# Last stage of a fused attention and feed-forward kernel: maxima ahead of the product, a doubled 64-column chunk, down products one step later

## Chip, cores, metric

One core of a Trainium2 chip runs one program. The metric is the device time of one execution in microseconds; for the kernel before, the median of the runs is 1047.38.

## The reference

Four layers run over x of shape (4, 1024, 256), each added to x: a cross attention, a feed-forward layer with routed low-rank experts, a second cross attention, and a gated feed-forward layer whose inputs and weights are quantised to a 4-bit grid with one scale for every 16 values. Only the last one matters here:

```python
def fp4_quant_dequant(x):
    xb = x.reshape(shape[:-1] + (shape[-1] // 16, 16))
    scale = jnp.maximum(jnp.max(jnp.abs(xb), axis=-1, keepdims=True) / 6.0, 1e-12)
    q = _GRID[jnp.searchsorted(_MID, jnp.abs(xb / scale))] * jnp.sign(xb / scale) * scale

gate, y = fp4_linear(x, w_gate), fp4_linear(x, w_up)      # 256 -> 704 each
x = x + fp4_linear(silu(gate) * y, w_down)                # 704 -> 256
```

`fp4_linear` quantises both of its operands. In the last layer x is the layer-normalised input.

## The kernel before

The 4096 rows of x make 32 tiles of 128 rows, and x stays on the chip in `X` from the first stage to the last. Four stages (a to d) follow one another, each a block with a barrier behind it. A stage runs a software pipeline over the tiles: each engine has a `step(i)` that issues its part for several tiles at once, and semaphores tie the engines together. Within an engine, instructions run in the order in which `step` issues them.

Stage b also prepares the weights of stage d: they are loaded, quantised, transposed by TensorE, and split into a high and a low part (`wgu`, `wd`), so that an fp32 product is three fast products: high times high, low times high, high times low (`split_product`, L116). `moves` (L795) lists the transposes; GpSimd writes the low parts (L918).

Stage d (from L1657) is the quantised feed-forward layer. A tile t goes through it like this, where i is the step:

- ScalarE writes the normalised tile into the last 256 of the 960 columns of `q_in` (`layernorm`, L1287). The first 704 columns take the hidden values of a tile four before it, so that one pass quantises both: quantisation step i handles the input of tile i + 4 and the hidden values of tile i - 1.
- The quantisation is a relay of engines. VectorE takes the block maxima, the scale and its reciprocal (`scales`, L1297 to L1306); GpSimd divides (`divided`, L1313, into `q_v`); ScalarE takes the enlarged absolute value (`enlarged`, L1319); VectorE rounds with two operations (`rounded`, L1326 and L1331, into `q_grid`); GpSimd multiplies by the scale again (`rescaled`, L1341, into `q_out`). `q_v`, `q_scale` and `q_out` have two buffers: the scale of step i (L1302) waits until the rescale of step i - 2 is done with its buffer.
- TensorE transposes the input (L1752); ScalarE and VectorE split it into a high and a low part (L1805, `low_x` L1689); TensorE makes the 18 gate and up products (L1763); ScalarE takes silu (L1812); VectorE multiplies (`product`, L1711), into `q_in`.
- After quantisation TensorE transposes the 704 hidden values in six chunks, five of 128 columns and a last one of 64 (`hidden`, L1771); ScalarE and VectorE split them (L1818 and L1821, `low_h` L1697 and L1700); TensorE makes six times three down products (`down`, L1779); VectorE adds the result to `X` (`residual`, L1705), and SP stores the tile.

VectorE's step i is: `rounded(i-2)`, `product(i-1)`, `low_x(i)`, `scales(i)`, `low_h(i-4)`, `residual(i-5)`. TensorE's is: hidden transposes of tile i - 4, gate and up products of tile i, input transposes of tile i + 1, down products of tile i - 4. GpSimd's is `rescaled(i-2)`, then `divided(i)`. The steps run from -1 to 36; those from 6 to 25 are a hardware loop of two steps a turn.

## Time and profile before

| | |
|---|---|
| runs without a profile | median 1047.38 us, lowest 1046.83 us |
| the profiled execution | 1041.3 us |
| its span, first to last instruction | 1039.5 us |
| mean granted TensorE clock | 0.952 of full speed |
| busy share: TensorE, VectorE, ScalarE, GpSimd | 90%, 76%, 53%, 35% |
| last stage | from about 780 us to the end |

The profile shows one execution; times are counted from its first instruction. PE is TensorE, DVE VectorE, ACT ScalarE, POOL GpSimd, SP SyncE; PEq and SPq are the queues that issue. A timeline row gives start and duration in us, engine, line, operation, output<-inputs, and, where the engine stood idle ahead of it, for how long and what released it. Instructions of one engine overlap a little, so the distance from start to start is what an instruction takes of the engine. 128x960 means 128 partitions by 960 columns. A granted clock of 1.00 is 2.4 GHz, of 0.50 1.2 GHz.

### The profile page before, as it was taken

The page shows a single profiled execution, that of the slowest core. Times are in us where ns is not written, and L with a number is a line of the kernel's source. Part 1 is how long each engine was busy: PE and PEld are TensorE (multiplying, and loading weights), DVE is VectorE, ACT ScalarE, POOL GpSimd, SP SyncE. Part 2 cuts the span into 40 slices and gives each one's busy share as a digit, 9 for nine tenths or more (in the row PEclk, how much of TensorE's full clock was granted, in tenths as well). Part 3 has the DMA queues.
Part 4 walks back from the last instruction along what each step waited for, and adds up shares of the span by engine and source line. Part 5 has one row for each costly group of instructions (what it writes and reads, how often), then busy time and mean ns, then how long its engine had stood idle before and what let it go on. Part 6 is the DMA issues. An engine that isn't in the chain of part 4 may idle for free. (4 is left out here: it accounts for less than half of the span.)

```text
span 1039.5 us, 21163 instructions
## 1 busy us (share of the span) xinstructions
PE 933.5 (90%) x6150; PEld 844.4 (81%) x6150; DVE 794.8 (76%) x1570; ACT 546.3 (53%) x1861; POOL 362.5 (35%) x307
## 2 busy tenths in 40 slices
PE   7959999886999978674889999999986899999997
PEld 5849999785999976663679999999975788888886
DVE  0867888665777765999867777777777999999985
ACT  3439888545888852223344554555552444444432
POOL 1423333451333334676311001001023545454542
PEclk9979999998999998987989999999997999999999
DMA  9320000000000004000000000000000000000000
GB/s 300 91 50 1 1 0 0 1 2 0 2 0 0 1 8 147 0 0 6 7 1 0 0 0 0 0 0 0 0 2 0 6 21 15 20 15 20 15 21 31
DMA packets 30036, 20.38 MB, mean 20 GB/s; under 512 B 15036, under 2 KB 28716, under 8 KB 29996
## 3 DMA queue, kind: packets, MB, share of 16 engines
q1 hardware_dynamic: 29996, 19.89, 6.6%
q8 instruction: 20, 0.33, 0.1%
q14 instruction: 20, 0.16, 0.1%
HBM read 15.37 MB, written 4.19 MB: 19 GB/s over the span
## 5 line engine op out<-in xcount | busy, mean ns | idle before, releaser
L713 ACT ACTIVATE sx<-sx,mn 128x77 f32<-128x77 f32 x512 | 176.5, 353 | 24.7 <-DVE mn L606 24.7
L668 POOL TENSOR_TENSOR pn<-sx,rs 128x1232 f32<-128x1232 f32 x32 | 72.1, 2253 | 126.6 <-DVE rs L613 126.6
L713 ACT ACTIVATION_READ_ACCUMULATOR sx<-sx,mn 128x1 f32 x512 | 99.1, 194 | 0.0
L1377 POOL TENSOR_TENSOR X<-X,crow 128x256 f32 (+1 forms) x32 | 23.5, 733 | 204.9 <-DVE xn L192 204.9
L1341 POOL TENSOR_TENSOR q_out<-q_grid,q_scale 128x960 f32<-128x960 f32 (+2 forms) x37 | 59.4, 1606 | 82.9 <-DVE q_grid L1331 73.2
L120 PE MATMUL d_ps_g<-wgu_high,xqT_high 128*128 128x512 f32 (+1 forms) x192 | 77.1, 401 | 11.8 <-DVE xqT_low L1689 11.8
L1313 POOL TENSOR_TENSOR q_v<-q_in,q_inv 128x960 f32<-128x960 f32 (+2 forms) x37 | 61.6, 1664 | 54.3 <-DVE q_inv L1306 54.3
L549 PE MATMUL a_ps_y<-VO_high,pT_high 128*128 (+1 forms) x320 | 79.9, 290 | 0.6 <-ACT pT_high L703 0.6
L120 PE MATMUL a_ps_s<-M_high,xnT_high 128*128 (+2 forms) x192 | 72.9, 380 | 6.3 <-DVE xnT_low L578 6.3
L549 PE MATMUL a_ps_y<-VO_low,pT_high 128*128 (+1 forms) x320 | 77.3, 281 | 0.0
L1448 PE MATMUL c_ps_o<-VB,c_pT 128*128 (+4 forms) x640 | 74.2, 272 | 0.0
L1448 PEld LDWEIGHTS c_ps_o<-VB,c_pT 128*128 128x128 f32 (+1 forms) x640 | 74.0, 192 | 0.0
L121 PE MATMUL d_ps_g<-wgu_low,xqT_high 128*128 128x512 f32 (+1 forms) x192 | 73.5, 383 | 0.0
L122 PE MATMUL d_ps_g<-wgu_high,xqT_low 128*128 128x512 f32 (+1 forms) x192 | 73.5, 383 | 0.0
L595 DVE SCALAR_TENSOR_TENSOR sx<-a_ps_s,bias_a 128x462 f32<-128x462 f32 (+1 forms) x96 | 55.8, 582 | 21.8 <-PE a_ps_s L122 19.3
L1493 ACT ACTIVATE c_xnT<-c_ps_x 128x256 f32<-128x256 f32 x32 | 12.3, 384 | 110.4 <-PE c_ps_x L1396 110.4
L121 PE MATMUL a_ps_s<-M_low,xnT_high 128*128 (+2 forms) x192 | 70.1, 365 | 0.0
L122 PE MATMUL a_ps_s<-M_high,xnT_low 128*128 (+2 forms) x192 | 69.8, 364 | 0.0
L1812 ACT ACTIVATE sg<-d_ps_g 128x704 f32<-128x704 f32 x32 | 24.3, 760 | 83.0 <-PE d_ps_g L122 83.0
L586 DVE TENSOR_TENSOR pT_low<-a_ps_p,pT_high 128x512 fp32r<-128x512 f32 (+2 forms) x128 | 56.0, 480 | 7.8 <-ACT pT_high L703 7.5
L549 PEld LDWEIGHTS a_ps_y<-VO_high,pT_high 128*128 128x128 f32 x320 | 60.7, 190 | 1.3 <-issue 0.8
L120 PE MATMUL d_ps_y<-wd_high,hqT_high 128*128 128x256 f32 x192 | 60.4, 315 | 0.6 <-DVE X L1705 0.6
(219 smaller groups left out, 2857.5 us busy)
## 6 DMA issues: line engine op xcount, KB each, us to landing
X<-in_x SPq DMA_DIRECT2D x4, 1024.0 KB, 8.8
out<-X SPq DMA_DIRECT2D x32, 128.0 KB, 1.7
wnat<-in_ffn_gu SPq DMA_DIRECT2D x1, 1408.0 KB, 7.6
mask<-in_mask_a SPq DMA_DIRECT2D x4, 308.0 KB, 6.1
mask<-in_mask_c SPq DMA_DIRECT2D x4, 308.0 KB, 6.2
WkT<-in_L_WkT SPq DMA_DIRECT2D x2, 512.0 KB, 5.0
WvT<-in_L_WvT SPq DMA_DIRECT2D x2, 512.0 KB, 6.9
Wq<-in_L_Wq SPq DMA_DIRECT2D x1, 1024.0 KB, 9.9
```

What stands on the lines that cost most here:

```text
L120: nc.tensor.matmul(out, lh, rh, start=first, stop=False, **kw)
L121: nc.tensor.matmul(out, lh, rl, start=False, stop=False, **kw)
L122: return nc.tensor.matmul(out, ll, rh, start=False, stop=last, **kw)
L549: mm = nc.tensor.matmul(ps_y[:, 0:D], left[0:KROWS[c], c, :], right[0:KROWS[c], c, b, :], start=(part == 0 and c == 0 and n == 0), stop=(p ...
L586: op = nc.vector.tensor_tensor(low, ps, high, ALU.subtract)
L595: nc.vector.scalar_tensor_tensor(out=by_head(sx[:, u, h0 * NK:h1 * NK]), in0=by_head(bank_cols(ps_s, h0, h1)), scalar=-1.0, in1=bias_a[:, ...
L668: nc.gpsimd.tensor_tensor(by_head(pn[:]), by_head(sx[:, u, :]), rs[:].unsqueeze(2).to_broadcast([P, H, NK]), ALU.mult).then_inc(norm_done, 1)
L713: op = nc.scalar.activation(s, s, ACT.Exp, bias=mn[:, k:k + 1], scale=-1.0, accum_out=sm[:, k:k + 1])
L1313: nc.gpsimd.tensor_tensor(blocks(span(i, v[u][:])), blocks(span(i, qin[u][:])), spread(span(i, inv[u][:])), ALU.mult).then_inc(v_done, 1)
L1341: nc.gpsimd.tensor_tensor(blocks(span(i, qout[u][:])), blocks(span(i, grid[:])), spread(span(i, scale[u][:])), ALU.mult).then_inc(q_done, 1)
L1448: mm = nc.tensor.matmul(ps_o[:, h0 * VW:(h1 + 1) * VW], pT[0:KROWS[c], c, :], VB[0:KROWS[c], c, b, 0:(h1 + 1 - h0) * VW], start=(c == 0), ...
L1812: nc.scalar.activation(sg[:], gate, ACT.Silu).then_inc(silu_done, 1)
```

## The change

There are four parts.

1. VectorE's order in a step is now `rounded(i-2)`, `block_maxima(i)`, `low_h(i-4)`, `reciprocals(i)`, `product(i)`, `low_x(i+1)`, `residual(i-5)`. `scales` is split into its maxima and the rest. Product and low part of x belong to the step of their tile's gate and up products, one step earlier than before.
2. The 64-column chunk of the hidden values is the first one, no longer the last. ScalarE copies its 64 columns beside themselves (`repeated`), at the end of its step, so that its transpose has 128 rows: the values twice. On the other side, rows 64 to 127 of the first chunk of the high weights hold the low weights, put there by a transfer in stage b. One product then gives high times high plus high times low, and two products of 128 rows take the place of three of 64.
3. High and low parts of the hidden values are written by one instruction for all 768 columns, no longer by two.
4. The down products of a tile are issued one step later, and the residual takes the product of its own step.

```diff
+def hidden_rows(c):
+    return slice(0, HALF) if c == 0 else slice(HALF + (c - 1) * P, HALF + c * P)
...
-            moves += [([dn[:, r, c * P:c * P + FROWS[c]] for r in range(DC)], [w[0:FROWS[c], c, :] for w in wd])
+            moves += [([dn[:, r, hidden_rows(c)] for r in range(DC)], [w[0:HALF if c == 0 else P, c, :] for w in wd])
...
-                    sp.wait_ge(ld_vb, 16 * len(places))
+                    sp.wait_ge(low_done, NGU + 1)
+                    sp.dma_start(wd[0][HALF:P, 0, :].bitcast(FP32), wd[1][0:HALF, 0, :].bitcast(FP32)).then_inc(ld_vb, 16)
+                    sp.wait_ge(ld_vb, 16 * (len(places) + 1))
...
+        def repeated(act, i, u):
+            act.wait_ge(q_done, count(i))
+            nc.scalar.activation(qout[u][:, 0:HALF], qout[u][:, HALF:P], ACT.Copy).then_inc(twice_done, 1)
...
-                        dve.wait_ge(hT_out, 2 * t + 2)
+                        dve.wait_ge(hT_out, t + 1)
...
-                        nc.vector.tensor_tensor(qin[u][:, 0:F], upper, sg[:], ALU.mult).then_inc(h_done, 1)
+                        nc.vector.tensor_tensor(qin[1 - u][:, 0:F], upper, sg[:], ALU.mult).then_inc(h_done, 1)
...
-                        if valid(i - 1):
-                            product(i - 1, u)
-                        if valid(i):
-                            low_x(i)
                         if has(i):
-                            scales(dve, i, u)
+                            block_maxima(dve, i, u)
                         if valid(i - 4):
                             low_h(i - 4, u)
+                        if has(i):
+                            reciprocals(dve, i, u)
+                        if valid(i):
+                            product(i, u)
+                        if valid(i + 1):
+                            low_x(i + 1)
                         if valid(i - 5):
                             residual(i - 5)
...
-                        pe.wait_ge(q_done, count(t + 1))
+                        pe.wait_ge(twice_done, t + 1)
...
-                        for c in range(FC):
-                            mm = split_product(nc, ps_y[:, 0:D], [h[0:FROWS[c], c, :] for h in hqT[u]],
-                                               [w[0:FROWS[c], c, :] for w in wd], c == 0, c == FC - 1)
+                        for n, h in enumerate(hqT[u]):
+                            nc.tensor.matmul(ps_y[:, 0:D], h[:, 0, :], wd[0][:, 0, :], start=(n == 0), stop=False)
+                        for c in range(1, FC):
+                            mm = split_product(nc, ps_y[:, 0:D], [h[:, c, :] for h in hqT[u]], [w[:, c, :] for w in wd],
+                                               False, c == FC - 1)
...
+                        if valid(i - 5) and (not ending or i == T):
+                            down(i - 5, 1 - u)
                         if ending and valid(i - 3):
                             hidden(i - 3, u)
-                        if valid(i - 4):
+                        if ending and valid(i - 4):
                             down(i - 4, u)
...
+                        if valid(i - 3):
+                            repeated(act, i - 2, u)
```

The instructions of VectorE in one step of the last stage, right behind the loop (step 27), before. L1326 and L1331 are `rounded`, L1711 `product`, L1689 `low_x`, L1297 to L1306 `scales`, L1697 and L1700 `low_h`, L1705 `residual`.

```order
L1326 SCALAR_TENSOR_TENSOR q_v1<-q_big1,q_v1 128x960 [waits q_big_done]
L1331 SCALAR_TENSOR_TENSOR q_grid<-q_big1,q_v1 128x960 [waits q_out_done,q_sum_done]
L1711 TENSOR_TENSOR q_in1<-d_ps_g,sg 128x704 [waits q_v_done,d_silu_done]
L1689 TENSOR_TENSOR xqT_low<-d_ps_x,xqT_high 128x256 [waits d_gu_done,d_xT_out]
L1297 TENSOR_REDUCE q_amax<-q_in1 128x60 [waits d_xn_ready,d_h_done]
L1302 TENSOR_SCALAR q_scale1<-q_amax 128x60 [waits q_out_done,q_amax_done]
L1304 RECIPROCAL q_inv1<-q_scale1 128x60 [waits q_scale_done]
L1306 TENSOR_SCALAR q_inv1<-q_inv1 128x60 [waits q_inv_done]
L1697 TENSOR_TENSOR hqT1_low<-d_ps_h,hqT1_high 128x640 [waits d_y_done,d_hT_out]
L1700 TENSOR_TENSOR hqT1_low<-d_ps_h,hqT1_high 64x128
L1705 TENSOR_TENSOR X<-X,d_ps_y 128x256 [waits d_y_done]
```

And now, where L1340 and L1345 are `rounded`, L1307 `block_maxima`, L1718 `low_h`, L1316 to L1320 `reciprocals`, L1729 `product`, L1710 `low_x`, L1723 `residual`:

```order
L1340 SCALAR_TENSOR_TENSOR q_v1<-q_big1,q_v1 128x960 [waits q_big_done]
L1345 SCALAR_TENSOR_TENSOR q_grid<-q_big1,q_v1 128x960 [waits q_out_done,q_sum_done]
L1307 TENSOR_REDUCE q_amax<-q_in1 128x60 [waits d_xn_ready,d_h_done]
L1718 TENSOR_TENSOR hqT1_low<-d_ps_h,hqT1_high 128x768 [waits d_y_done,d_hT_out]
L1316 TENSOR_SCALAR q_scale1<-q_amax 128x60 [waits q_out_done,q_amax_done]
L1318 RECIPROCAL q_inv1<-q_scale1 128x60 [waits q_scale_done]
L1320 TENSOR_SCALAR q_inv1<-q_inv1 128x60 [waits q_inv_done]
L1729 TENSOR_TENSOR q_in0<-d_ps_g,sg 128x704 [waits q_v_done,d_silu_done]
L1710 TENSOR_TENSOR xqT_low<-d_ps_x,xqT_high 128x256 [waits d_gu_done,d_xT_out]
L1723 TENSOR_TENSOR X<-X,d_ps_y 128x256 [waits d_y_done]
```

Product and low part of x have moved from behind the rounding to behind the reciprocals, the low part of the hidden values is one instruction and stands ahead of the scale, and the product goes into the other buffer of `q_in`.

TensorE in the loop, from the input transposes into the down products, before:

```order
L1752 MATMUL d_ps_x<-ident,q_out1 128x128 [waits d_xT_low,q_out_done]
L1752 MATMUL d_ps_x<-ident,q_out1 128x128
L1775 REGISTER_ALU
L120 MATMUL d_ps_y<-wd_high,hqT0_high 128x256 [waits d_x_done,d_hT_low]
L121 MATMUL d_ps_y<-wd_low,hqT0_high 128x256
L122 MATMUL d_ps_y<-wd_high,hqT0_low 128x256
```

And now:

```order
L1772 MATMUL d_ps_x<-ident,q_out1 128x128 [waits d_xT_low,q_out_done]
L1772 MATMUL d_ps_x<-ident,q_out1 128x128
L1797 REGISTER_ALU [waits d_hT_low]
L1799 MATMUL d_ps_y<-wd_high,hqT1_high 128x256 [waits d_x_done]
L1799 MATMUL d_ps_y<-wd_high,hqT1_low 128x256
L126 MATMUL d_ps_y<-wd_high,hqT1_high 128x256
L127 MATMUL d_ps_y<-wd_low,hqT1_high 128x256
L128 MATMUL d_ps_y<-wd_high,hqT1_low 128x256
```

The down products read the other buffer of the hidden values (that of the tile before), and the first chunk takes two products, both with the high weights. The last chunk's three products of 64 rows, which ended the group, are gone.

ScalarE in the second step of the loop, from the hidden copy to the end of the step, before:

```order
L1817 REGISTER_ALU [waits d_hT_done]
L1818 ACTIVATE hqT1_high<-d_ps_h 128x640 [waits d_y_done]
L1821 ACTIVATE hqT1_high<-d_ps_h 64x128
L1319 ACTIVATE q_big0<-q_v0 128x960 [waits q_v_done]
L1812 ACTIVATE sg<-d_ps_g 128x704 [waits d_h_done,d_gu_done]
L1802 REGISTER_ALU
L1805 ACTIVATE xqT_high<-d_ps_x 128x256 [waits d_gu_done,d_xT_done]
L1287 ISA [waits q_v_done]
L1287 REGISTER_ALU
L1287 ACTIVATE q_in0<-X,shift,rstd 128x256
```

And now:

```order
L1841 REGISTER_ALU [waits d_hT_done]
L1842 ACTIVATE hqT1_high<-d_ps_h 128x768 [waits d_y_done]
L1333 ACTIVATE q_big0<-q_v0 128x960 [waits q_v_done]
L1836 ACTIVATE sg<-d_ps_g 128x704 [waits d_h_done,d_gu_done]
L1829 ACTIVATE xqT_high<-d_ps_x 128x256 [waits d_gu_done,d_xT_done]
L1297 ISA [waits q_v_done]
L1297 REGISTER_ALU
L1297 ACTIVATE q_in0<-X,shift,rstd 128x256
L1362 ACTIVATE q_out1<-q_out1 128x64 [waits q_out_done]
```

The hidden copy is one instruction, and the step ends with the copy of 64 columns of `q_out`, which waits for GpSimd's rescale.

## Rows read from the trace of the kernel before

**Rows 1.** Windows view: stretch, length, busy us (instructions) of PE, PEld, DVE, ACT, POOL, clock.

```profile
841.44:988.73 147.29, 147.29 (x881) 127.16 (x880) 143.74 (x221) 65.39 (x121) 73.23 (x40) 1.00 0.05 18
```

**Rows 2.** Timeline of VectorE, one step: start, duration, line, output<-inputs.

```profile
944.66 1.16 DVE L1331 SCALAR_TENSOR_TENSOR q_grid<-q_big,q_v 128x960 f32<-128x960 f32 x1
945.74 0.89 DVE L1711 TENSOR_TENSOR q_in<-d_ps_g,sg 128x704 f32<-128x704 f32 x1
946.54 0.41 DVE L1689 TENSOR_TENSOR xqT_low<-d_ps_x,xqT_high 128x256 fp32r<-128x256 f32 x1
946.87 1.14 DVE L1297 TENSOR_REDUCE q_amax<-q_in 128x60 f32<-128x960 f32 x1
948.05 0.19 DVE L1302 TENSOR_SCALAR q_scale<-q_amax 128x60 f32<-128x60 f32 x1
948.84 0.20 DVE L1306 TENSOR_SCALAR q_inv<-q_inv 128x60 f32<-128x60 f32 x1
950.31 1.65 DVE L1326 SCALAR_TENSOR_TENSOR q_v<-q_big,q_v 128x960 f32<-128x960 f32 x1
```

**Rows 3.** Timeline of GpSimd, the same step.

```profile
946.06 1.83 POOL L1341 TENSOR_TENSOR q_out<-q_grid,q_scale 128x960 f32<-128x960 f32 x1 [2.53 <-DVE q_grid L1331]
949.12 1.83 POOL L1313 TENSOR_TENSOR q_v<-q_in,q_inv 128x960 f32<-128x960 f32 x1 [1.23 <-DVE q_inv L1306]
```

**Rows 4.** Timeline of GpSimd and of VectorE, entry to the last stage.

```profile
781.26 0.62 POOL L1341 TENSOR_TENSOR q_out<-q_grid,q_scale 128x256 f32<-128x256 f32 x1 [1.63 <-DVE q_grid L1331]
781.99 0.17 DVE L1302 TENSOR_SCALAR q_scale<-q_amax 128x16 f32<-128x16 f32 x1 [0.48 <-POOL q_out L1341]
```

**Rows 5.** Timeline of TensorE, a step near the end.

```profile
997.67 0.88 PE L1771 MATMUL d_ps_h<-ident,q_out 128*128 128x128 f32 x6
...
1002.37 0.36 PE L120 MATMUL d_ps_y<-wd_high,hqT_high 128*128 128x256 f32 x1
...
1004.11 0.28 PE L122 MATMUL d_ps_y<-wd_high,hqT_low 128*128 128x256 f32 x1
...
1004.87 0.88 PE L1771 MATMUL d_ps_h<-ident,q_out 128*128 128x128 f32 x6
```

**Rows 6.** Timeline of ScalarE, the step of rows 2.

```profile
951.16 0.76 ACT L1812 ACTIVATE sg<-d_ps_g 128x704 f32<-128x704 f32 x1 [2.23 <-PE d_ps_g L122]
...
952.08 0.60 ACT L1287 ACTIVATE q_in<-X,shift,rstd 128x256 f32 x1
...
955.19 0.26 ACT L1821 ACTIVATE hqT_high<-d_ps_h 64x128 fp32r<-64x128 f32 x1
```

**Rows 7.** Timeline of VectorE, the first steps of the last stage.

```profile
782.49 0.18 DVE L1306 TENSOR_SCALAR q_inv<-q_inv 128x16 f32<-128x16 f32 x1
...
784.59 0.42 DVE L1689 TENSOR_TENSOR xqT_low<-d_ps_x,xqT_high 128x256 fp32r<-128x256 f32 x1
...
792.05 0.89 DVE L1711 TENSOR_TENSOR q_in<-d_ps_g,sg 128x704 f32<-128x704 f32 x1 [3.82 <-ACT sg L1812]
...
798.27 0.89 DVE L1711 TENSOR_TENSOR q_in<-d_ps_g,sg 128x704 f32<-128x704 f32 x1 [0.62 <-ACT sg L1812]
...
820.35 0.88 DVE L1711 TENSOR_TENSOR q_in<-d_ps_g,sg 128x704 f32<-128x704 f32 x1
```

**Rows 8.** Timeline of VectorE and TensorE, the drain.

```profile
1017.64 0.89 DVE L1711 TENSOR_TENSOR q_in<-d_ps_g,sg 128x704 f32<-128x704 f32 x1 [0.69 <-ACT sg L1812]
...
1030.33 0.87 PE L1771 MATMUL d_ps_h<-ident,q_out 128*128 128x128 f32 x6 [0.54 <-POOL q_out L1341]
...
1036.76 0.42 DVE L1705 TENSOR_TENSOR X<-X,d_ps_y 128x256 f32<-128x256 f32 x1 [2.76 <-PE d_ps_y L122]
```

**Rows 9.** SP's waits (total, times, longest) and the tile wd_low (durations in ns).

```profile
SPq L827 <- PEq L827: 11.2, 1, 11.2
...
L918 POOL TENSOR_TENSOR wd_low<-xn,wd_high x6: 722/733/739, 498.0 to 509.9; 128x256 fp32r<-128x256 f32 x5, 64x256 fp32r<-64x256 f32 x1
```

**Rows 10.** Windows view, gate and up products of tile 2.

```profile
799.55:805.25 5.70, 5.70 (x20) 4.70 (x20) 5.56 (x6) 0.34 (x1) 2.68 (x1) 0.70 0.00 0
```

More of the change, by code:

```diff
@@ L54 @@
 FC = -(-F // P)
-FROWS = [min(P, F - c * P) for c in range(FC)]
+HALF = F - (FC - 1) * P
+assert 2 * HALF == P
 GU = 2 * F // P
@@ L1243, in build @@
         pair = lambda name, n: [place(held_c, f"{name}{u}", [P, n]) for u in range(2)]
-        qin, v, big, qout = (pair("q_" + n, W) for n in ("in", "v", "big", "out"))
+        qin, v, big = (pair("q_" + n, W) for n in ("in", "v", "big"))
+        qout = pair("q_out", HALF + W)
         scale, inv = (pair("q_" + n, W // BLK) for n in ("scale", "inv"))
@@ L1248, in build @@
         rstd_done = folds["d"][2]
+        twice_done = sem("d_twice_done")
         shift_done, xn_ready, xT_done, xT_out, xT_low, gu_done, silu_done, h_done = (
@@ L1288, in layernorm, with block_maxima @@
                                  scale=rstd[:, bass.ds(t, 1)]).then_inc(xn_ready, 1)
-        def scales(dve, i, u):
+        def block_maxima(dve, i, u):
             n = count(i)
@@ L1295, in scales, with reciprocals @@
                 dve.wait_ge(xn_ready, i + AHEAD + 1)
-            m, s, r = (span(i, b[:]) for b in (amax, scale[u], inv[u]))
+            m = span(i, amax[:])
             nc.vector.tensor_reduce(m, blocks(span(i, qin[u][:])), AX.X, ALU.max, apply_absolute_value=True
                                     ).then_inc(amax_done, 1)
+        def reciprocals(dve, i, u):
+            n = count(i)
+            m, s, r = (span(i, b[:]) for b in (amax, scale[u], inv[u]))
             dve.wait_ge(amax_done, n)
@@ L1340, in rescaled @@
                 pool.wait_ge(xT_done, i + AHEAD - 1)
-            nc.gpsimd.tensor_tensor(blocks(span(i, qout[u][:])), blocks(span(i, grid[:])), spread(span(i, scale[u][:])),
+            nc.gpsimd.tensor_tensor(blocks(span(i, qout[u][:, HALF:])), blocks(span(i, grid[:])), spread(span(i, scale[u][:])),
                                     ALU.mult).then_inc(q_done, 1)
+        def repeated(act, i, u):
+            act.wait_ge(q_done, count(i))
+            nc.scalar.activation(qout[u][:, 0:HALF], qout[u][:, HALF:P], ACT.Copy).then_inc(twice_done, 1)
         def attention_c():
@@ L1625, in step @@
                             if is_tile(t, T):
-                                scales(dve, -4, 0)
-                                scales(dve, -3, 1)
+                                block_maxima(dve, -4, 0)
+                                reciprocals(dve, -4, 0)
+                                block_maxima(dve, -3, 1)
+                                reciprocals(dve, -3, 1)
                             if valid(t - 1):
@@ L1636, in step @@
                             if is_tile(t, T + 1):
-                                scales(dve, -2, 0)
+                                block_maxima(dve, -2, 0)
+                                reciprocals(dve, -2, 0)
                             if valid(t - 2):
@@ L1666, in build @@
             gate, upper = ps_g[:, 0:F], ps_g[:, F:2 * F]
-            FULL = sum(r == P for r in FROWS)
             FIRST, LO, HI, LAST = -1, BEHIND + 1, T - BEHIND - 1, T + BEHIND
```

13 lines of the change are left out of this document (4 added, 9 removed).

## Prediction

> **What bounds the kernel now.** I read the windows view first, then the timelines of VectorE, GpSimd and TensorE inside the last stage, then its first and last steps. The change leaves the stages ahead of the last one as they are, but for one transfer, so only the last quarter of the span, from about 782, is at stake.
>
> Twenty steps run from one L1331 at 841.44 to another at 988.73 [rows 1]: 147.29 / 20 = 7.36 us a step (221 VectorE instructions, 11 in a step). TensorE is busy for all of it, at a granted clock of 1.00, and VectorE for 143.74, so busy shares don't say which one decides. The starts on VectorE do [rows 2]. From L1331 (944.66) to L1302 (948.05) are 3.39 us; L1302 comes 0.04 after the end of L1297 (946.87 + 1.14), so VectorE's own work ended last there. But L1302 also waits for GpSimd's L1341, which starts 1.40 after L1331 and takes 1.83 [rows 3]; where GpSimd did end last, L1302 began 0.11 after its end (781.26 + 0.62, then 781.99) [rows 4]. So GpSimd's release falls at 1.40 + 1.83 + 0.10 = 3.33 us after L1331, only 0.06 ahead of VectorE's own work.
>
> From L1302 to L1306 are 0.79. Then GpSimd takes over: L1313 starts 0.28 after L1306 and ends at 950.95 [rows 3]. L1326 was issued at 950.31 and ended at 951.96, 1.01 after GpSimd's end; the same kind of operation on as many columns without GpSimd beside it, L1331, takes 1.16 [rows 2]. So L1326 stood still until GpSimd was through. From L1306 to the end of L1326 are 3.12, and some 0.05 more to the next L1331. Sum: 0.79 + 3.17 + 3.39 = 7.35, against 7.36 measured. The step is a chain through VectorE and GpSimd. TensorE's own need shows near the end, where nothing holds it: from one group of hidden transposes to the next are 1004.87 - 997.67 = 7.20 [rows 5].
>
> **The change part by part.**
>
> VectorE, first half. Between the second rounding operation and the scale operation there now stand the maxima and the merged low part, no longer product, low part of x and maxima. Start to start: 1.08 (L1331 to L1711), 1.06 for the maxima (1.14 less the 0.08 by which neighbours overlap), and the low part of 768 columns. Operations that read the same two kinds of memory took 0.41 for 256 columns (L1689) and 0.89 for 704 (L1711) [rows 2], so 0.96 for 768, start to start 0.88. Sum 3.02. GpSimd's release stays at 3.33: VectorE has 0.37 less to do and then waits 0.31, and the half shrinks from 3.39 to 3.33. Bounds: the release can't be later than 3.39, as L1302 didn't wait for it in these steps; if it came early enough not to matter, the half is 3.02. I take 3.33.
>
> VectorE, second half. From the last reciprocal step to the first rounding operation stand product (0.80 start to start), low part of x (0.33) and residual (0.33, as many columns), after 0.2: 1.66, where 1.47 stood (948.84 to 950.31). GpSimd's division ends 2.11 after that step's start as before, and the rounding operation again ends 1.01 later. Nothing gained, nothing lost.
>
> So a step loses 0.06. Over the 24 steps that run like this: -1.4 us.
>
> TensorE. The stretch from the first down product to the hidden transposes is 2.50 now (1002.37 to 1004.87); of it the 64-row group, from the last 128-row product (1004.11) to the transposes, is 0.76 [rows 5]. Two 128-row products at 0.12 (15 of them fill 1002.37 to 1004.11) and 0.12 to the transposes replace it, so about 2.10 to 2.20. TensorE's need falls from 7.20 to about 6.85. In the middle this only lengthens its wait for the low part of x, to about 0.45 a step.
>
> Product and low part of x now close a loop with TensorE inside one step: where that loop alone ran, L1711 to L1711 took 792.05 to 798.27, 6.22 us [rows 7]. That is below 7.30, so the product doesn't wait for silu. In it silu starts 4.2 after the low part of x has ended (946.54 + 0.41, then 951.16) [rows 2, 6], 4.0 of them the gate and up products.
>
> The down products a step later: residual now takes the product of its own step. From the end of the low part of x: gate and up 4.0, transposes 0.15, down products 2.15, 0.2 to VectorE, 6.5 us; residual is issued 7.2 after it. Covered, by 0.7.
>
> ScalarE gets a copy of 64 columns at the end of each step and waits there for GpSimd; behind it stands only the next hidden copy, whose transposes aren't done yet. Its price isn't in the trace; the nearest row is L1821, 0.26 [rows 6], and the merge of L1818 and L1821 gives 0.1 back. The hidden transposes wait for the copy: 4.2 to silu, 1.52 to the end of the layernorm operation (951.16 to 952.68), copy 0.26, 0.1, transposes 0.88 make 6.96, again under 7.30. So 0; from 0.6 for the copy on it would decide.
>
> The new transfer waits for the first of six low chunks, which GpSimd writes at 498.0, the last at 509.9; at the end of that block SP waited 11.2 us for the others [rows 9]. It lands behind that cover: 0. It would cost only what it lasted beyond those 11 us, once.
>
> The first steps. The low part of x for tile 0 stood behind the statistics and a rounding, at 784.59. Now it follows L1306, which starts at 782.49 [rows 7], so 782.57: 2.0 us earlier, and the first loop with it: product 0 at 790.0 for 792.05, product 1 at 796.2. Gate and up of tile 2 ran at a mean clock of 0.70 and took 5.70 [rows 10], after TensorE had stood still for some 2 us (silu and its signal before 798.27 put the end of the gate and up products ahead at about 797.3, the next begin at 799.55); that pause stays, so I leave the step its 1.7 extra: product 2 at 804.1. From there VectorE's chain: 0.80 + 0.33 to the first rounding, 1.18, 3.33, 0.79, 0.20 to product 3 at 810.7; 7.3 to product 4 at 818.0, where it stood at 820.35 [rows 7]. Lead 2.4.
>
> The last steps. After -1.4 the lead is 3.8. The tiles without new input make the operations shorter one step earlier before than after, which takes 0.7 back. Then three steps bound by TensorE, 7.20 to 6.85: -1.1. The drain is longer: between the last product and its maxima there now stand a residual that waits for one more down product, and a rounding. For 704 columns VectorE's 1.16 scales to 0.9, GpSimd's 1.83 to 1.4. From the last product: 1.7 to the end of that residual, two roundings 1.8, maxima and low part 1.8, scale and reciprocal 0.7, division 1.7, a rounding behind GpSimd 0.8 + 0.9, rescale 1.45, again 0.8 + 0.9 and 1.45, copy 0.35, and to the last residual 1036.76 - 1030.33 less 2 x 0.35 for two shorter down groups, 5.7: 20.0, against 1036.76 - 1017.64 = 19.1 [rows 8]. So +1.0 with rounding.
>
> Sum: -2.4 - 1.4 + 0.7 - 1.1 + 1.0 = -3.2 us. The profiled execution's span is 1039.5, its time 1041.3; the median of the runs shown, 1047.38, is 6 above. The same gain from the median gives 1044.2.
>
> **The rivals.**
>
> The scale operation doesn't wait for GpSimd. For it: the release is only known to be no later than 3.39. Against it: where it did end last, start + duration + 0.11 held [rows 4]. Then a step is 0.79 + 3.17 + 3.02 = 6.98, 0.37 less, over 24 steps -8.9 in place of -1.4: 1036.7. The Trainium skill, Perfetto Trace Analysis, section GPSIMD Instruction, says that a GpSimd instruction's reported span is unreliable and is better timed by start-to-start spacing; taken at its word it makes this rival likelier, and the one wait in [rows 4] is all that speaks against the page here.
>
> TensorE's clock falls in the middle. TensorE would stand still 0.45 a step, not 0.16. At a mean clock of 0.70 gate and up took 5.70 in place of 4.0 [rows 10], so the loop of product and low part of x would take 6.22 + 1.7 = 7.9: VectorE waits for silu, 0.6 a step more than forecast. From 6 such steps in 24 the gain is gone; with all of them it is +14.4 - 3.2 = +11.2: 1058.6. Against it: the clock is 1.00 throughout [rows 1], and the pauses stay under half a microsecond. The Trainium skill, TensorE: Matmul & The Clock Gate, section "A second HAM failure mode: psum-queue depth-cycling", tells of a kernel whose clock went to and fro because TensorE idled briefly but often between groups; no steady stretch of this trace shows it.
>
> The change buys nothing: the first steps keep their time, since something else of the stage before holds gate and up of tile 0, and the drain grows by more than the last steps gain: 1047 to 1049.
>
> **How the numbers follow.** Forecast (a gain of 1 to 6): 0.58. No wait for GpSimd (1036.7): 0.17. Nothing bought: 0.15. Clock: 0.10, half of it under 1053. The time is 1044.2; the range from 1035.5 to 1049.5 leaves out most of the clock case and a little of the others. 2% (21 us) is about what a measurement of this kernel can tell from no change. TensorE's floor of 6.85 caps the gain at about 24 x 0.5 + 4 = 16 us, so faster by over 2% needs something not in these rows: 0.02. Slower by over 2% needs the clock case and more: 0.03. Within 2%: 0.95.
>
> **What would show it.** Right: steps of 7.3 in the middle; idle time of about 0.3 us on VectorE ahead of the scale operation, released by GpSimd's rescale; TensorE waiting for the low part of x for 0.4 to 0.5 a step; product 0 at about 790; steps near 6.85 just before the end. Wrong: no such idle time and steps near 7.0 (first rival); clock below 1.00 in the middle, with VectorE waiting for silu (second); the hidden transposes waiting for ScalarE's copy; the end of the stage before delayed by the new transfer.

## The result, and the profile after

The changed kernel takes 1037.59 us (median of 12 runs) beside 1044.11 for the kernel before on the same chip: a ratio of 0.9942, 95% interval 0.9922 to 0.9961, about 6 us less; the ratio leaves out one run of each kernel that was far longer (1571.25 and 1082.99 us). By 2% that is no change. The forecast was 3.2 us less.

The profiled execution took 1040.4 us with a span of 1038.5. It entered the last stage later than the one before: tile 0 is transposed at 784.88, there at 780.30. That is no effect of the change: two experiments below whose stages ahead of it are those of the changed kernel entered at 780.31 and 779.92, and one that leaves the kernel before as it was there at 785.09. So the comparison is made inside the last stage, from the transposes of tile 0 to the start of the last residual: 256.46 us before, 250.92 after, 5.5 less.

VectorE and GpSimd, one step in the middle of the last stage (timeline; the last entry is the idle time ahead and what released it), answer to [rows 2, 3]:

```profile
940.51 1.16 DVE L1345 SCALAR_TENSOR_TENSOR q_grid<-q_big,q_v 128x960 f32<-128x960 f32 x1
941.58 1.15 DVE L1307 TENSOR_REDUCE q_amax<-q_in 128x60 f32<-128x960 f32 x1
942.64 0.95 DVE L1718 TENSOR_TENSOR hqT_low<-d_ps_h,hqT_high 128x768 fp32r<-128x768 f32 x1
943.84 0.20 DVE L1316 TENSOR_SCALAR q_scale<-q_amax 128x60 f32<-128x60 f32 x1 [0.24 <-POOL q_out L1355]
...
946.20 1.54 DVE L1340 SCALAR_TENSOR_TENSOR q_v<-q_big,q_v 128x960 f32<-128x960 f32 x1
947.86 1.16 DVE L1345 SCALAR_TENSOR_TENSOR q_grid<-q_big,q_v 128x960 f32<-128x960 f32 x1
```
```profile
941.90 1.83 POOL L1355 TENSOR_TENSOR q_out<-q_grid,q_scale 128x960 f32<-128x960 f32 x1 [2.44 <-DVE q_grid L1345]
```

From L1345 to the scale operation (L1316) are 3.33 us, 0.24 of them idle, and GpSimd released it 1.39 + 1.83 + 0.11 after L1345 began. The windows view answers to [rows 1]; the waits (total us, times, longest) are those of 840 to 1000:

```profile
830.89:984.14 153.25, 147.03 (x905) 130.14 (x904) 145.31 (x211) 73.33 (x127) 76.80 (x42) 1.00 0.05 18
```
```profile
PEld d_ps_g L126 <- DVE xqT_low L1710: 11.1, 22, 0.7
...
DVE q_scale L1316 <- POOL q_out L1355: 5.0, 20, 0.4
```

The 153.25 us are 21 steps, 7.30 each. TensorE, busy without a gap before, now stands idle for 6.2 of them (0.30 a step, where 0.45 was forecast), waiting for the low part of x.

The first steps and the last product, VectorE, answer to [rows 7, 8]; behind them TensorE near the end, to [rows 5]:

```profile
787.15 0.41 DVE L1710 TENSOR_TENSOR xqT_low<-d_ps_x,xqT_high 128x256 fp32r<-128x256 f32 x1
...
794.04 0.89 DVE L1729 TENSOR_TENSOR q_in<-d_ps_g,sg 128x704 f32<-128x704 f32 x1 [2.04 <-ACT sg L1836]
...
800.25 0.89 DVE L1729 TENSOR_TENSOR q_in<-d_ps_g,sg 128x704 f32<-128x704 f32 x1 [2.04 <-ACT sg L1836]
...
806.48 0.89 DVE L1729 TENSOR_TENSOR q_in<-d_ps_g,sg 128x704 f32<-128x704 f32 x1 [2.13 <-ACT sg L1836]
...
814.25 0.89 DVE L1729 TENSOR_TENSOR q_in<-d_ps_g,sg 128x704 f32<-128x704 f32 x1 [1.29 <-ACT sg L1836]
...
1014.89 0.89 DVE L1729 TENSOR_TENSOR q_in<-d_ps_g,sg 128x704 f32<-128x704 f32 x1 [0.69 <-ACT sg L1836]
```
```profile
1000.57 0.36 PE L1799 MATMUL d_ps_y<-wd_high,hqT_high 128*128 128x256 f32 x1
...
1002.68 0.82 PE L1791 MATMUL d_ps_h<-ident,q_out 128*128 128x128 f32 x6
...
1009.41 0.82 PE L1791 MATMUL d_ps_h<-ident,q_out 128*128 128x128 f32 x6
```

The first loops take 6.2 us, the one that ends at 814.25 takes 7.77. Near the end the down group takes 2.11 (1000.57 to 1002.68), and one TensorE-bound step 6.73 in place of 7.20. Gate and up of tile 0 begin at a granted clock of 0.50 in both kernels. Behind them two stretches at a lower clock remain, gate and up of tile 3 (answers to [rows 10]) and the down products of tile 29, which take 3.62 us there:

```profile
807.76:813.26 5.50, 5.50 (x19) 4.51 (x19) 4.14 (x6) 0.34 (x1) 2.06 (x2) 0.69 0.00 0
```
```profile
1026.28:1029.90 3.62, 3.62 (x21) 3.62 (x19) 1.65 (x2) 1.07 (x2) 1.39 (x1) 0.53 0.06 19
```

### The profile page after: what moved, and what is told of

Same layout as the page of the kernel before. It is cut to its first block and busy times, and to the rows that moved or that the text cites. A ratio compares the mean times of both kernels' runs of the same rounds, so it can differ in the third digit from the quotient of the medians.

```text
span 1038.5 us, 21068 instructions
## 1 busy us (share of the span) xinstructions
PE 927.1 (89%) x6118; PEld 844.0 (81%) x6118; DVE 781.3 (75%) x1538; ACT 552.5 (53%) x1861; POOL 360.6 (35%) x307
## 5 line engine op out<-in xcount | busy, mean ns | idle before, releaser
L1327 POOL TENSOR_TENSOR q_v<-q_in,q_inv 128x960 f32<-128x960 f32 (+2 forms) x37 | 59.4, 1604 | 45.0 <-DVE q_inv L1320 43.9
L555 PEld LDWEIGHTS a_ps_y<-VO_low,pT_high 128*128 128x128 f32 x320 | 61.2, 191 | 0.0
```

The costliest lines, as they stand in the source:

```text
L555: mm = nc.tensor.matmul(ps_y[:, 0:D], left[0:KROWS[c], c, :], right[0:KROWS[c], c, b, :], start=(part == 0 and c == 0 and n == 0), stop=(p ...
L1327: nc.gpsimd.tensor_tensor(blocks(span(i, v[u][:])), blocks(span(i, qin[u][:])), spread(span(i, inv[u][:])), ALU.mult).then_inc(v_done, 1)
```

## The experiments

Twelve kernels ran, each timed in five rounds beside the kernel before. The parts come from the rows of each one's profiled execution: us from the transposes of tile 0 to product 4, from there to product 28, to product 31, and to the last residual. Product n is VectorE's multiplication for tile n, and the way from the last of them to the last residual is called the drain. Where the intervals of two kernels overlap, the difference between them rests on the rows of one execution each; the start of the eight kernels that share it lies between 35.67 and 35.83.

| kernel | ratio to before (95%) | start | 4 to 28 | 28 to 31 | drain | sum |
|---|---|---|---|---|---|---|
| before | 1 | 40.05 | 176.02 | 21.27 | 19.12 | 256.46 |
| after | 0.9942 (0.9922 to 0.9961) | 35.83 | 174.50 | 19.68 | 20.91 | 250.92 |
| order alone | 1.0744 (1.0706 to 1.0782) | 35.76 | 241.86 | 30.63 | 23.21 | 331.46 |
| order and late down products | 0.9957 (0.9937 to 0.9977) | 35.74 | 174.64 | 21.03 | 20.59 | 252.00 |
| doubling alone | 0.9950 (0.9927 to 0.9973) | 40.11 | 175.98 | 19.83 | 16.60 | 252.52 |
| order, residual early | 1.0086 (1.0059 to 1.0113) | 35.77 | 183.53 | 22.09 | 21.05 | 262.44 |
| after, late low part of x | 0.9976 (0.9954 to 0.9997) | 39.33 | 174.57 | 19.69 | 20.94 | 254.53 |
| after, dear copy | 0.9970 (0.9952 to 0.9988) | 36.50 | 174.61 | 19.69 | 22.71 | 253.51 |
| before, four scale buffers | 0.9999 (0.9977 to 1.0021) | 39.95 | 175.41 | 21.31 | 19.26 | 255.93 |
| after, four scale buffers | 0.9886 (0.9847 to 0.9925) | 35.69 | 167.55 | 19.83 | 20.92 | 243.99 |
| the same, switch at 28 | 0.9923 (0.9901 to 0.9946) | 35.70 | 171.29 | 22.38 | 18.39 | 247.76 |
| the same, switch at 31 | 0.9907 (0.9876 to 0.9937) | 35.67 | 167.61 | 21.96 | 20.71 | 245.95 |
| the same, own-step down products | 0.9934 (0.9911 to 0.9957) | 35.68 | 173.81 | 20.90 | 18.94 | 249.33 |
| the same, TensorE kept busy | 0.9866 (0.9837 to 0.9895) | 34.49 | 167.87 | 19.82 | 19.70 | 241.88 |

**Order alone.** Of the change, only VectorE's order.

```diff
-                        if valid(i - 1):
-                            product(i - 1, u)
-                        if valid(i):
-                            low_x(i)
                         if has(i):
-                            scales(dve, i, u)
+                            block_maxima(dve, i, u)
                         if valid(i - 4):
                             low_h(i - 4, u)
+                        if has(i):
+                            reciprocals(dve, i, u)
+                        if valid(i):
+                            product(i, u)
+                        if valid(i + 1):
+                            low_x(i + 1)
```

> The kernel before with the order of VectorE's work alone taken from the change (maxima and low part of the hidden tile, then scales, product, low part of x); the 64-row chunk keeps its three products and two copies, the down products stay in their step. Theory: steps of 7.30 in the middle, since TensorE's need of 7.20 still lies under it; the start gains 4 to 4.6 us as in the changed kernel; the three TensorE-bound steps near the end take about 7.1 each, not 6.56 (+1.6 against the changed kernel); the drain is shorter by what the shifted down products cost. Together 0 to 2 us above the changed kernel, 4 to 6 below the one before. Rival (the shorter TensorE group is what gains): steps of 7.35 or more with TensorE without idle time, and at most 2 us below the kernel before.

Both missed by far: steps of 9.75 to 11.2, 77 us more than before. One step, VectorE and TensorE:

```profile
901.49 0.41 DVE L1712 TENSOR_TENSOR X<-X,d_ps_y 128x256 f32 x1
...
910.11 0.89 DVE L1718 TENSOR_TENSOR q_in<-d_ps_g,sg 128x704 f32<-128x704 f32 x1 [1.77 <-ACT sg L1821]
910.91 0.41 DVE L1696 TENSOR_TENSOR xqT_low<-d_ps_x,xqT_high 128x256 fp32r<-128x256 f32 x1
911.25 0.41 DVE L1712 TENSOR_TENSOR X<-X,d_ps_y 128x256 f32 x1
```
```profile
902.05 0.36 PE L120 MATMUL d_ps_y<-wd_high,hqT_high 128*128 128x256 f32 x1 [2.39 <-DVE X L1712]
...
904.55 0.87 PE L1780 MATMUL d_ps_h<-ident,q_out 128*128 128x128 f32 x6
```

The down products of step i wait for the residual of step i. That now stands behind the product, which waits for silu and so for gate and up of the same step; behind the down products on TensorE stand the hidden transposes and the next gate and up. The loop closes in 911.25 - 901.49 = 9.76 us. TensorE stands idle for 2.3 to 2.4 us in every step, and in every third one the granted clock falls behind that (0.60 in 911.77 to 915.68). The Trainium skill, TensorE: Matmul & The Clock Gate, section "A second HAM failure mode: psum-queue depth-cycling", tells of a clock going to and fro where TensorE idles briefly and often between groups; here the trace agrees, while in the steady steps of the changed kernel, with 0.30 us idle in each, the clock stayed at 1.00.

**Order and late down products**: the changed kernel without the doubled chunk, shown against the order alone.

```diff
+                        if valid(i - 5) and (not ending or i == T):
+                            down(i - 5, 1 - u)
                         if ending and valid(i - 3):
                             hidden(i - 3, u)
-                        if valid(i - 4):
+                        if ending and valid(i - 4):
                             down(i - 4, u)
```

> The changed kernel with the doubled chunk undone: VectorE's new order and the down products one step later stay, the 64-row chunk has its three products and two copies again, ScalarE's copy is gone. Theory (order and late down products belong together, as the order puts the residual behind the product of its own step; the doubling gains only where TensorE sets the step): middle steps 7.30 as in the changed kernel, not the 9.75 to 11.2 of the order alone; the three TensorE-bound steps near the end about 7.1 each in place of 6.56; the drain 1 to 2 us longer than in the changed kernel, since its last five tiles have two hidden copies and longer product groups. Together 2 to 5 us above the changed kernel, 1 to 4 below the one before. Rival (TensorE's longer group decides in the middle too, as the residual was covered by only 0.7): steps of 7.4 to 7.65, 3 to 9 us more again.

Steps of 7.32 in the middle, as in the changed kernel; its 4 to 28 is 174.64 beside 174.50, the sum 1.1 above it, where 2 to 5 were expected. The three steps near the end take 7.01 each. The drain missed: 0.3 shorter, not 1 to 2 longer; its clock is 1.00 throughout.

**Order, residual early**: the order alone with `residual(i-5)` ahead of `product(i)`.

```diff
+                        if valid(i - 5):
+                            residual(i - 5)
                         if valid(i):
                             product(i, u)
                         if valid(i + 1):
                             low_x(i + 1)
-                        if valid(i - 5):
-                            residual(i - 5)
```

> The order alone (steps of 9.75 to 11.2 on the kernel before) with one instruction moved: the residual of step i stands ahead of the product, not behind the low part of x; the down products stay in their step. Theory (the order alone made a loop: gate and up, silu, product, low part of x, residual, then the down products that waited for that residual, hidden transposes, gate and up again): the loop is cut, the middle step is 7.3 to 7.35, the time that of the order with late down products, 1036 to 1039 or 3 to 5 below the kernel before. Rival (something else of the order, such as the low part of the hidden tile ahead of the scales or the falling clock itself, holds TensorE): steps stay above 9.

Half right. Of the 75 us by which the order alone lengthened the last stage 69 are gone, so that loop was the cause; but the steps alternate between 7.3 and 7.98, since the residual, now behind the scales, still comes as late as TensorE's own turn (waits, 850 to 960):

```profile
DVE q_in L1718 <- ACT sg L1821: 8.5, 14, 0.9
PEld d_ps_y L120 <- issue: 4.7, 8, 0.7
PE d_ps_y L120 <- DVE X L1712: 3.1, 7, 0.5
```

**Doubling alone**: the changed kernel with VectorE's order and the place of the down products of before.

```diff
+                        if valid(i - 1):
+                            product(i - 1, u)
+                        if valid(i):
+                            low_x(i)
...
-                        if valid(i):
-                            product(i, u)
-                        if valid(i + 1):
-                            low_x(i + 1)
...
```

> The changed kernel with VectorE's order and the place of the down products of the kernel before: only the doubled 64-column chunk is left (one product group of two, one hidden copy, one low part, ScalarE's copy). Theory: middle steps as before, 7.3 to 7.36, since VectorE and GpSimd set them; the start as before; the three TensorE-bound steps near the end 6.6 to 6.85 in place of 7.1; the drain as before but for shorter product groups (-0.3 each for the last two) and the copy (+0.3). Together 1 to 3 us below the kernel before, 3 to 5 above the changed one. Rival (the shorter TensorE group is what gains): the time of the changed kernel, 6 below the one before.

The middle is that of before to 0.04 us (175.98, 176.02), as the theory has it; everything it gains, 3.9 us, comes after product 28. But the time is not told from the changed kernel's by the intervals. The miss is in the drain, 16.60 for 19.12: it runs at a clock of 1.00 throughout, where the kernel before had 0.58 in 1021 to 1025:

```profile
1021.00:1025.00 4.00, 2.95 (x14) 2.95 (x15) 3.44 (x6) 1.94 (x4) 1.79 (x2) 0.58 0.10 33
```

**Late low part of x**: the one instruction moved back.

```diff
+                        if is_tile(i, 0):
+                            low_x(0)
                         if has(i):
                             block_maxima(dve, i, u)
...
-                        if valid(i + 1):
+                        if valid(i + 1) and not is_tile(i, -1):
                             low_x(i + 1)
```

> The changed kernel with one instruction moved back: the low part of x for tile 0 stands again in step 0 behind the statistics and the rounding. Theory (the start's 4 us come from this one instruction: 2.0 directly, the rest since the fall of TensorE's clock then meets a tile whose products VectorE doesn't wait for): product 0 about 2.0 us later, the whole 2 to 4.5 us longer than the changed kernel. Rival (the order inside the steps is what shortens the start, as product and low part of x no longer stand behind the rounding): within 1 us of the changed kernel by tile 4.

As the theory: 3.5 of the start's 4.2 us are this instruction's (39.33 for 35.83), 2.7 at product 0 and 0.8 more by tile 4. The slow gate and up are again those of tile 2 (799.64 to 805.16, clock 0.69).

**Dear copy**: 704 columns copied to a spare buffer ahead of ScalarE's copy.

```diff
+            nc.scalar.activation(junk[:], qout[u][:, HALF:HALF + F], ACT.Copy).then_inc(junk_done, 1)
             nc.scalar.activation(qout[u][:, 0:HALF], qout[u][:, HALF:P], ACT.Copy).then_inc(twice_done, 1)
```

> The changed kernel with one more ScalarE instruction ahead of the copy of 64 columns: it copies 704 columns into a buffer that nothing reads, some 0.7 us more ahead of the hidden transposes. Theory (the way from silu over the copy and the hidden transposes back to gate and up takes 6.96 with a copy of 0.26, so it decides from a copy of 0.6 on): that way becomes 7.65, the middle step 7.6 to 7.7 in place of 7.30, 7 to 9 us more than the changed kernel. Rival (the copy lies beside the down products, which end later than it): steps of 7.30 to 7.40 and at most 2 us more.

The theory fell for the middle: 174.61 there, steps of 7.3, though the two copies now end 2.34 us after silu's start (904.48 - 902.14).

```profile
902.14 0.76 ACT L1840 ACTIVATE sg<-d_ps_g 128x704 f32<-128x704 f32 x1 [2.06 <-PE d_ps_g L128]
...
903.05 0.60 ACT L1298 ACTIVATE q_in<-X,shift,rstd 128x256 f32 x1
903.54 0.79 ACT L1365 ACTIVATE q_junk<-q_out 128x704 f32<-128x704 f32 x1
904.23 0.25 ACT L1366 ACTIVATE q_out<-q_out 128x64 f32<-128x64 f32 x1
905.52 0.81 ACT L1846 ACTIVATE hqT_high<-d_ps_h 128x768 fp32r<-128x768 f32 x1 [1.04 <-PE d_ps_h L1795]
...
909.55 0.76 ACT L1840 ACTIVATE sg<-d_ps_g 128x704 f32<-128x704 f32 x1 [2.32 <-PE d_ps_g L128]
```

2.34, then 1.04 to the hidden copy, then 4.03 to the next silu: 7.41 is this step. So the way is just as long as the step with 1.04 us of copies, and some 0.3 shorter than forecast. TensorE's hidden transposes do wait for the copy now, for 4.4 us in 19 steps of 840 to 1000, and they use up TensorE's idle time for it: TensorE itself waits no longer for the low part of x there. The 2.6 us it does cost lie at the start (0.7) and in the drain (1.8), where the copy is on the path and the clock was 0.50 in 1022 to 1026. The two were not separated.

**Four scale buffers**, on the changed kernel and on the one before: the scale operation then waits for the rescale of step i-4. The hardware loop takes four steps a turn for it and covers steps 8 to 23, no longer 6 to 25.

```diff
-            if has(i - 2):
-                dve.wait_ge(q_done, count(i - 2))
+            if has(i - 4):
+                dve.wait_ge(q_done, count(i - 4))
```

> The changed kernel with four buffers for the scales in place of two, so that the scale operation of step i waits for GpSimd's rescale of step i-4, not of step i-2; the loop of the last stage is unrolled by four for it. Theory (VectorE and GpSimd in turn set the middle step, and the 3.33 us from the second rounding to the scale operation are GpSimd's release): the idle 0.25 us ahead of the scale operation go, this half becomes about 3.02, the step 0.79 + 3.17 + 3.02 = 6.98 in place of 7.30, over 21 to 24 steps 7 to 8 us less than the changed kernel. Rival 1 (the scale operation reads and writes SBUF alone and stands still beside GpSimd as the rounding does, whatever it waits for): it now starts earlier and lasts until GpSimd's end; the half stays 3.33, the step 7.30, the time that of the changed kernel. Rival 2 (TensorE's group is the next bound, at 6.56 to 6.85): the step falls to 6.98 all the same, and TensorE's wait for the low part of x falls from 0.3 to about 0.1 a step.

> The kernel before with four buffers for the scales and nothing else. Theory (there the scale operation starts 0.04 after VectorE's own maxima, so GpSimd's release, 0.06 ahead of it, is not what it waits for): steps of 7.36 to 7.37 as before, within 1.5 us of the kernel before; the 7 us that the same four buffers bring on the changed kernel exist only after VectorE's first half is shortened. Rival (the release binds in the kernel before as well, the trace just names the last of two): steps of 7.1 or less, 5 us or more below.

Both came as the theory had it. On the kernel before nothing moves (0.9999): GpSimd's release was not what it waited for. On the changed kernel the step falls to 7.01 and the last stage by 6.9 us. Not all of that need be the buffers. Behind the loop, GpSimd's rescale of the changed kernel begins 1.24 after L1345 and not 1.39, so that the release comes at 3.17 and the step takes 7.11 for the loop's 7.31:

```profile
977.03 1.16 DVE L1345 SCALAR_TENSOR_TENSOR q_grid<-q_big,q_v 128x960 f32<-128x960 f32 x1
...
980.20 0.19 DVE L1316 TENSOR_SCALAR q_scale<-q_amax 128x60 f32<-128x60 f32 x1
```
```profile
978.27 1.83 POOL L1355 TENSOR_TENSOR q_out<-q_grid,q_scale 128x960 f32<-128x960 f32 x1 [2.29 <-DVE q_grid L1345]
```

Four steps more lie outside the loop with four buffers, an estimated 4 x 0.2 = 0.8 us of the 6.9; a loop of four steps a turn with two buffers was not run on the changed kernel. Two scale operations on VectorE, the first with four buffers, the second where the switch at 28 put it right behind the maxima, and GpSimd beside each:

```profile
909.58 1.16 DVE L1346 SCALAR_TENSOR_TENSOR q_grid<-q_big,q_v 128x960 f32<-128x960 f32 x1
...
912.58 0.26 DVE L1317 TENSOR_SCALAR q_scale<-q_amax 128x60 f32<-128x60 f32 x1
912.87 0.53 DVE L1319 RECIPROCAL q_inv<-q_scale 128x60 f32<-128x60 f32 x1
```
```profile
981.97 1.12 DVE L1317 TENSOR_SCALAR q_scale<-q_amax 128x44 f32<-128x44 f32 x1
983.13 0.43 DVE L1319 RECIPROCAL q_inv<-q_scale 128x44 f32<-128x44 f32 x1
```
```profile
910.96 1.83 POOL L1356 TENSOR_TENSOR q_out<-q_grid,q_scale 128x960 f32<-128x960 f32 x1 [2.43 <-DVE q_grid L1346]
```
```profile
981.22 1.83 POOL L1356 TENSOR_TENSOR q_out<-q_grid,q_scale 128x960 f32<-128x960 f32 x1 [2.29 <-DVE q_grid L1346]
```

Rival 1 named a real mechanism: the scale operation does stand still beside GpSimd (1.12 at 981.97 for 0.19 alone, through 0.04 after GpSimd's end). The Trainium skill, SBUF — State Buffer, section Who interferes with whom, lists `tensor_scalar` among the operations that can contend with GpSimd, when its operands let it use two ports, and says that the loser blocks fully; this row agrees. Yet in the middle it costs little, 0.26 for 0.20 at 912.58, as VectorE comes to it only 0.2 ahead of GpSimd's end. Standing so, the operation behind it begins 0.08 after GpSimd's end (981.22 + 1.83, then 983.13), while after a released wait it began 0.34 after it (941.90 + 1.83, then 944.07).

**Switch at 28 and at 31**: four scale buffers, and in the last steps the old order, with the scales right behind the maxima.

```diff
+                        tail = isinstance(i, int) and i >= TAIL
+                        if tail and i > TAIL and valid(i - 1):
+                            product(i - 1, 1 - u)
+                        if tail and i > TAIL and valid(i):
+                            low_x(i)
...
```

> The kernel with four buffers for the scales, and in its last steps, from step 28 on, VectorE's old order: product and low part of x behind the next rounding, maxima and scales right behind the product, the low part of the hidden tile last. Theory (the drain of the changed kernel is some 4 us longer than that of the doubling alone, 20.9 to 16.6, because rounding, residual and low part stand between the last product and its scales): the drain falls to about 17; the switch makes one group of gate and up products wait once for the low part of x behind a rounding, about 2 us. Together 0 to 3 us below the kernel with four scale buffers. Rival (the product's lead over the chain of roundings, which the new order gives at the start, is only given back at the switch in place of the drain): the time of the kernel with four scale buffers, within 1 us.

> The same with the switch in step 31, when no further gate and up products wait for a low part of x: only the last product stands behind the last rounding of its predecessor, and its maxima and scales follow at once. Theory: the scales of the last hidden tile end about 1.3 to 1.6 us earlier after the same gate and up products, nothing of TensorE's waits in return: 1 to 1.6 us below the kernel with four scale buffers. Rival (the drain is bound by the transposes and down products of the tiles before, or by GpSimd beside the rounding): within 0.5 us of that kernel.

Theory and rival both missed, in both runs: 3.8 and 2.0 us more in the last stage. At 28 the drain is 2.5 shorter, but the switch itself costs 6.3, as two products come 10.4 and 8.9 after their predecessors. At 31 the last product comes 2.1 later, behind a rounding that stands still beside GpSimd, and the drain is only 0.2 shorter.

**Own-step down products**, with the residual ahead of the product, on four scale buffers.

```diff
-                        if valid(i - 5) and (not ending or i == T):
-                            down(i - 5, 1 - u)
...
-                        if ending and valid(i - 4):
+                        if valid(i - 4):
                             down(i - 4, u)
```

> The kernel with four scale buffers, the down products back in their own step, and the residual ahead of the product. Theory (with the residual out of the loop the shift of the down products isn't needed; in the drain the last product is no longer followed by a residual that waits for TensorE): middle step 7.0 as with four scale buffers, the drain 0.5 to 1.5 shorter than its 20.9, together 0 to 1.5 us below it. Rival (down products in their own step wait for the low part of the hidden tile): steps of 7.1 or more, slower than it by 2 or more.

The rival's side: steps of 7.05 to 7.5, 5.3 us more, though not for its reason: TensorE waits for the residual (3.9 us in 850 to 960), as in the order with the residual early. The drain is 2.0 shorter.

**TensorE kept busy**, on four scale buffers.

```diff
+                        if isinstance(i, int) and -1 <= i <= 2:
+                            idle(ps_h, 10)
...
+                        if is_tile(i, T) or is_tile(i, T + 1):
+                            idle(ps_x, 7 if i == T else 14)
```

> The kernel with four scale buffers; TensorE transposes the identity, which nothing reads, 10 times ahead of the gate and up products of tiles 0 to 3 and 7 and 14 times where it waits in the drain. Theory (the two stretches at a lower granted clock, gate and up of tile 3 and the down products near the end, follow on TensorE's pauses and are what made the start and the drain differ from the forecast): both stretches run at 1.00; product 3 comes 1.5 earlier after product 2 (6.2 in place of 7.76), of which VectorE's chain lets 0.5 to 1.5 through; the drain is 1 to 1.5 shorter; together 1 to 3 us below the kernel with four scale buffers. Rival (the clock falls whatever TensorE does there): the same stretches at 0.7, and the time of that kernel or up to 1 us more.

As the theory: gate and up of tile 3 and the drain run at full clock,

```profile
801.50:810.00 8.50, 6.95 (x40) 5.83 (x38) 6.23 (x10) 3.35 (x7) 3.71 (x3) 1.00 0.00 0
1013.50:1018.50 5.00, 4.05 (x34) 3.62 (x33) 4.32 (x6) 1.33 (x3) 2.73 (x2) 1.00 0.08 27
```

product 3 follows product 2 by 6.21 for 7.76, of which 1.2 us are left at product 4; the drain is 1.2 shorter. 2.1 us less in the trace; by the timed intervals it is not told from four scale buffers alone. Both beat the kernel before. This one beats the changed kernel as well; the interval of four scale buffers alone just touches that kernel's (0.9925, 0.9922).

## Why it came so

**The middle.** The mechanism was right: GpSimd's release at 3.33, steps of 7.30, TensorE waiting for the low part of x. Four buffers remove the wait and bring most of what the first rival promised, so the wait was real. That rival itself fell, and so did the second: the clock was 1.00 in the middle. The Trainium skill, Perfetto Trace Analysis, section GPSIMD Instruction, calls GpSimd's reported spans unreliable; here start plus span plus 0.11 gave the release to 0.01 us. The term was mis-sized, 1.5 for 0.7: from product 5 to 25 the steps gave 1.1 us, as forecast, and the step from 4 to 5 gave 0.4 more. The 0.7 for the narrower last operations did not show in the sum (21.22 from product 25 to 28, both before and after): the step with the narrower operations was 0.43 longer (7.00 for 6.57), but the two ahead of it, behind the loop, were 0.22 shorter each (7.11 for 7.33), since GpSimd's release comes at 3.17 there and no longer at 3.33. The forecast took the loop's 3.33 for all steps.

**The start.** The step that failed: "that pause stays, so I leave the step its 1.7 extra". The low part of x came 2.0 earlier as said, product 0 2.6 for the 2.0 said, but the clock fell at tile 3, not 2. Product 2 so came 21.6 after the transposes of tile 0, where 23.8 was forecast, and the slow loop at tile 3 ran over work of VectorE that the forecast put behind it. 4.2 in place of 2.4, most of it from one instruction.

**The three steps near the end** gave 1.6 in place of 1.1. The down group shrank by 0.39 (2.50 to 2.11) as said, and the way from the hidden transposes to gate and up by 0.06 (0.63 to 0.57), so that a step bound by TensorE takes 6.73 for 7.20. From the start of gate and up of tile 28 to that of tile 31 this gave 1.1 (21.64 to 20.50), as forecast. The other 0.5 was not in the forecast: product 28 began 5.73 behind the start of its gate and up, before 5.30, and VectorE made up for that by product 31 (4.91, before 4.93).

**The drain** grew by 1.8, not 1.0. The term that was off is the way from the last copy to the last residual, counted as 5.7, which took 7.1 (1028.74 to 1035.80): the down products of tile 29 ran at a clock of 0.53 and took 3.62 in place of 2.11, and the last hidden transposes stood behind them until 1029.90. With TensorE kept busy, on four scale buffers, the drain is 1.2 shorter. In the kernel before the clock had fallen earlier (1021 to 1025) and was back at 1.00 where the 5.7 was read.

**The total.** Three parts gained more than forecast (by 0.8, 1.8 and 0.5) and the drain lost 0.8 more. The four misses add up to 3.9 us, and only 2.3 of them are left in the sum (5.5 for 3.2), as the drain's went the other way: that much is luck.

**ScalarE's copy and the late down products** cost nothing in the middle, as said. The bound of 0.6 for the copy was too low: 1.04 still fits there. The cover of the late down products was the most important number of the change: without that shift the order is 77 us slower than the kernel before (1.0744), and with the residual moved instead still 9 slower (1.0086). The new transfer is hidden: 0.56 us at 509.0, and SP's wait at the end of that block is still 9.4 us.

**What the parts are worth.** By the rows, the doubling alone gives 3.9 us, order and late down products alone 4.5, both together 5.5; the timed intervals of the three overlap. They do not add, and nearly all that is missing lies in the drain: the doubling alone makes it 2.5 shorter, order and late down products alone 1.5 longer, both together 1.8 longer. The first two drains run at a clock of 1.00 and that of the changed kernel doesn't, where the fall costs some 1.5 (3.62 for 2.11); how much of the rest is the order of the work stays open. Why the fall at the start moves from tile 2 to tile 3 is not settled either; that TensorE's pauses bring it about is shown by the run that fills them.

## What to carry to other kernels

Before an order is changed, follow each moved instruction round to whoever waits for it: here the place of the residual, an instruction of 0.4 us that the expectation for the order alone left out, decided over 77 us. When a cut shortens one side of a two-engine chain, look for the wait that comes next, since a spare buffer there can be worth more than the cut (6 to 7 us here, loop of four included, and nothing before it). A step that gains at the start of a pipeline may give it back in the drain, so price both ends and take the granted clock of each from the rows.

## What was not expected of the hardware

A scale operation that stood still beside GpSimd was through 0.04 us after GpSimd's end; one that waited for GpSimd's signal began 0.11 after it and ran 0.20. By these two rows, letting the two meet is 0.26 us cheaper, counted from GpSimd's end to the start of the next operation. And ten transposes that nothing reads, ahead of each of the first four groups of gate and up, kept TensorE's clock at 2.4 GHz for gate and up of tile 3, where it had fallen to a mean of 0.69 in the changed kernel, after pauses of 1.9 us in each loop; pauses of 0.8 us were left beside the transposes.
